# Expert stage of a five-stage kernel: the block plan carried in TensorE's registers, with one side branch per block

### What is the reference?

```python
gate_probs = softmax(x @ gate_w.T)            # 1024 tokens, E = 8 experts
top_v, top_i = top_k(gate_probs, 2)
for e in range(E):                            # H = 512, F = 2048
    h = silu(x @ w1[e] + b1[e])
    y = h @ w2[e] + b2[e]
    out = out + y * comb_w[..., e:e + 1]      # comb_w: 0 for tokens that did not pick e
```

### What does the change do?

Only TensorE's program in the expert stage changes. Two registers of TensorE hold the owner and the side of the coming block. They are filled once ahead of the loops, and then in each block behind layer 1, from the plan entry of block s+1: one load from SBUF gives the owner, and the side is the owner's parity (before, it was a second load). A block copies them and branches once on the side; each of the two bodies holds layer 1, the waits, the register loads, both groups of transposes and layer 2 with the side as a constant. The wait for the expert's second four weight pieces moves from behind the transposes to ahead of them.

```diff
-        def block(s):
+        owner_reg = e.alloc_register("ex_owner")
+        side_reg = e.alloc_register("ex_side")
+
+        def next_owner(s):
+
             x = e.value_load(plan[0:1, ds(s + PLAN_OWNER, 1)], min_val=0, max_val=E - 1)
-            side = e.value_load(plan[0:1, ds(s + PLAN_SIDE, 1)], min_val=0, max_val=1)
+            e.reg_mov(owner_reg, x)
+            e.reg_mov(side_reg, x % 2)
+
+        def both_layers(s, x, side):
+
             e.wait_ge(wlo_done, x * EX_PIECES + KD)
             e.wait_ge(xlo_done, s + 1)
-            with e.If(side < 1):
-                layer1(s, 0)
-            with e.Else():
-                layer1(s, 1)
+            layer1(s, side)
+            e.wait_ge(wlo_done, x * EX_PIECES + EX_PIECES)
+            next_owner(s + 1)
             turn_back(s)
             turn(s + 1)
-            e.wait_ge(wlo_done, x * EX_PIECES + EX_PIECES)
-            with e.If(side < 1):
-                layer2(s, 0)
+            layer2(s, side)
+
+        def block(s):
+            x = e.snap(owner_reg, min_val=0, max_val=E - 1)
+            side = e.snap(side_reg, min_val=0, max_val=1)
+            with e.If(side > 0):
+                both_layers(s, x, 1)
             with e.Else():
-                layer2(s, 1)
+                both_layers(s, x, 0)
+
+        next_owner(0)
 
         blocks(e, block)
```

### What does the profiler show before the change?

The page is one execution under the profiler, slowest core; times in us unless marked ns, Lnnn a source line. Parts: engine busy times, 40 slices in busy tenths (PEclk is TensorE's granted clock), DMA queues, the critical chain, the costliest instruction groups (busy, mean ns, idle before and its releaser), DMA issues.

```text
span 1489.0 us, 42058 instructions
## 1 busy us (share of the span) xinstructions
PE 1206.5 (81%) x16654; PEld 936.9 (63%) x16655; DVE 1007.8 (68%) x1699; ACT 768.8 (52%) x1281; POOL 331.0 (22%) x373
## 2 busy tenths in 40 slices
PE   4735799997769999855689998667999899999985
PEld 2205676764557676432345554647899899899884
DVE  3668888888788888868666765665475475575421
ACT  2226667676657767512743342425465475575421
POOL 0121223333223333512000000054121122121111
PEclk9767899999899999979699999568999999999998
DMA  4043000003100000230320000445363364363111
GB/s 145 1 157 118 12 5 5 5 4 123 58 12 5 5 5 4 101 128 16 103 91 1 0 0 0 175 146 169 132 246 134 129 246 134 134 239 131 32 24 16
DMA packets 37718, 118.82 MB, mean 80 GB/s; under 512 B 10184, under 2 KB 14280, under 8 KB 27664
## 3 DMA queue, kind: packets, MB, share of 16 engines
q1 hardware_dynamic: 32416, 107.26, 19.5%
q0 software_dynamic: 5232, 10.62, 3.6%
HBM read 104.68 MB, written 12.17 MB: 78 GB/s over the span
## 4 chain that ended last, share of the span: by engine, by line
PE 41%; issue 5%; DVE 4%; POOL 2%; ACT 2%; DMA 1%; POOLq 0%; DVEq 0%; ACTq 0%
PE banks L2369 13%; PE banks L2382 12%; PE banks L1880 6%; PE banks L1910 3%; POOL who_table L2415 1%; PE banks L2313 1%; PE banks L1936 1%; PE banks L2356 1%; PE banks L1949 1%; POOL eb_row_x L2438 1%; ACT ab_wi_hi L1749 1%; PE banks L2306 1%; PE banks L1959 1%; PE banks L2347 1%; DMA eb_xg<-un_rows,eb_row_x 0%
## 5 line engine op out<-in xcount | busy, mean ns | idle before, releaser
L2369 PE MATMUL banks<-eb_x_hi,eb_w_hi 128*128 128x96 f16 x1536 | 205.0, 209 | 50.4 <-issue 41.4
L2369 PE MATMUL banks<-eb_x_lo,eb_w_hi 128*128 128x96 f16 x1536 | 204.8, 209 | 0.0
L2369 PE MATMUL banks<-eb_x_hi,eb_w_lo 128*128 128x96 f16 x1536 | 204.6, 209 | 0.0
L2382 PE MATMUL banks<-eb_h_hi,eb_w_hi 128*128 128x96 f16 x1536 | 200.9, 207 | 2.4 <-DVE eb_h_lo L2204 2.4
L1118 PE MATMUL banks<-mb_u_hi,mb_wi_hi 128*128 (+3 forms) x1088 | 192.2, 222 | 12.5 <-ACT mb_ca L845 10.7
L2382 PE MATMUL banks<-eb_h_hi,eb_w_lo 128*128 128x96 f16 x1536 | 200.8, 207 | 0.0
L2382 PE MATMUL banks<-eb_h_lo,eb_w_hi 128*128 128x96 f16 x1536 | 200.8, 207 | 0.0
L1118 PE MATMUL banks<-mb_u_hi,mb_wi_lo 128*128 (+3 forms) x1088 | 191.9, 222 | 0.0
L1118 PE MATMUL banks<-mb_u_lo,mb_wi_hi 128*128 (+3 forms) x1088 | 191.7, 222 | 0.0
L2369 PEld LDWEIGHTS banks<-eb_x_hi,eb_w_hi 128*128 128x128 f16 x1536 | 153.1, 100 | 51.4 <-issue 51.4
L2197 DVE TENSOR_TENSOR eb_hb<-banks,eb_b 128x384 f32<-128x384 f32 x96 | 53.4, 557 | 156.7 <-PE banks L2369 154.5
(11 more groups left out here) (445 smaller groups left out, 3011.0 us busy)
## 6 DMA issues: line engine op xcount, KB each, us to landing
eb_raw<-e_w SPq DMA_DIRECT2D x64, 1024.0 KB, 6.7
mb_ring<-m_in_w SPq DMA_DIRECT2D x8, 1072.0 KB, 5.7
ab_raw<-a_in_w SPq DMA_DIRECT2D x4, 1154.0 KB, 9.1
mb_ring<-m_out_w SPq DMA_DIRECT2D x4, 1024.0 KB, 5.6
xcm<-x_cm SPq DMA_DIRECT2D x4, 512.0 KB, 5.1
t_res<-x_tm SPq DMA_DIRECT2D x1, 2048.0 KB, 9.5
t_kept<-t_res SPq DMA_DIRECT2D x8, 256.0 KB, 2.0
mb_wi_hi<-t_kept SPq DMA_DIRECT2D x1, 2048.0 KB, 8.7
```

The lines of the kernel that those rows point to most:

```text
L2369: o = e.matmul(ps[:, j, c * ROWS:(c + 1) * ROWS], a[:, side, k, f * P:(f + 1) * P], b[:, k, :], start=(k == 0 and m == 0), stop=(k == KD - ...
L2382: o = e.matmul(ps[:, 5, k * ROWS:(k + 1) * ROWS], a[:, side, KD + j, c * D + k * P:c * D + (k + 1) * P], b[:, j, c * ROWS:(c + 1) * ROWS], ...
```

### What were the times without the change?

| | before |
|---|---|
| median of 3 runs | 1490.76 us |
| profiled execution, its own time | 1490.81 us |
| its span in the profile | 1489.0 us |
| TensorE matmuls busy, whole span | 1206.5 us (81%) |
| VectorE busy, whole span | 1007.8 us (68%) |
| ScalarE busy, whole span | 768.8 us (52%) |
| 1250 to 1300 us, in the expert stage: TensorE / VectorE / ScalarE busy | 44.88 / 29.64 / 27.23 us of 50 |
| granted TensorE clock in that stretch | 1.00 |

### Faster or slower?

The kernel now needs 1.6% less time.

The changed kernel takes 1466.98 us (median of 4 runs, 1466.52 to 1468.78), against 1490.33 us before (median of 4, 1488.72 to 1492.66). The ratio is 0.9844, with a 95% interval of 0.9827 to 0.9861: 1.6% faster, 23.4 us. The ratios in this document are those on record; the quotients of the medians differ from them by up to 0.0015.

The account below looks back on a forecast made before the run. TensorE was taken to bound the kernel where the change acts. A gain of 0.75 us a block over 24 blocks gives 18 us, so 1490.8 less 18 gives 1473 us, between 1459 and 1491.

Parts of the forecast that it names:

- The gap is loads more than jump and branch: Before layer 1 at each block's start: the two register loads, estimated at 0.6 us each, make most of the 1.75 us.
- The sequencer's lead is used twice: Middle and end of a block: the load kept follows layer 1's queued matmuls, 0.45 us uncovered before the transposes; block gains 0.75 us.
- Dropping the second branch gives nothing: Ahead of layer 2: TensorE's sequencer runs ahead by more than such a jump costs, so dropping this branch alone gains nothing.
- Multiplying by 24 blocks: Whole expert stage: 0.75 us gained in each of 24 blocks gives 18 us, with no other engine close enough to take it back.
- The way to the other side: Middle load stalls the transposes, start keeps its gap (jump, longer code's fetch): 0.5 us more a block, 1503 us; slower 0.13.

### Why was the prediction right, and where its terms were off?

The forecast was 1473 us (1459 to 1491), faster with a chance of 0.73; 1466.98 us was measured, 23.4 us less than before instead of 18.

**Main cause.** TensorE bounds the expert stage, and before each repeated block it stood still for 1.4 to 1.9 us, for the most part because its sequencer loaded two registers from SBUF, one after the other, between the last matmul of one block and the first of the next. The change removes one load and puts the other behind layer 1's matmuls, where most of it runs while those still run. Over the last eleven blocks of the first loop a block went from 18.90 to 17.94 us. Taking only the second load away gave 0.58 us of these 0.96 us; carrying the other in registers, with two branches kept, 0.33 us more (18.32 to 17.99 us); the merged branch the last 0.05 us. Loading the side again in the middle of the changed kernel cost 0.72 us a block and 12.8 us in all.

**The gap is loads more than jump and branch: right.** The prediction put each load at 0.6 us of the 1.75 us, as an estimate. Taking one away saved 0.58 us a block. Its other figure, 1.9 us as the mean of 22 gaps, holds two stops of 5.4 and 2.6 us on first passes through the code; over the eleven steady blocks the mean was 1.63 us.

**The sequencer's lead is used twice: right, and mis-sized at the block's start.** The prediction left 0.45 us of the remaining load uncovered before the transposes; 0.27 to 0.30 us were measured, with 0.17 us of lost overlap in the transposes behind it, so this term was met. At the block's start the sum left 0.55 us (1.75 less two loads of 0.6); 0.03 to 0.46 us were measured, 0.22 us on average. With both loads gone from there the start lost 1.41 of its 1.63 us, and not 1.2. So a block gained 0.96 us in place of 0.75. By the Trainium skill, "Perfetto Trace Analysis", section "Tensor Engine Instruction (MATMUL, LD_WEIGHTS)", the sequencer pushes a matmul into a wait queue and is then ready for the next instruction. By that rule register work behind matmuls is hidden up to what is queued, and this trace agrees: the load behind layer 1 started at 1179.2 us and the matmuls ahead of it ended at 1179.90 us.

**Dropping the second branch gives nothing: right for the steady block, not for the first pass.** With both loads left at the block's start, the kernel with merged branches took 0.9987 of the time before (0.9966 to 1.0007). With carried registers, two branches took 1470.75 us where one took 1467.90 us on the same chip. The intervals overlap, so that this term (about 3 us) is likely and not proven. The prediction read the one wait ahead of layer 2 in the kernel before, 2.4 us, as a wait for VectorE, as the profile lists it. The trace shows another cause: VectorE's instruction ended at 1441.6 us, but the second branch ran until 1442.2 us, and layer 2 began at 1442.5 us. That branch (L2401) between 1438 and 1444 us:

```profile
L2401 PEldq COMPARE_BRANCH  x1: 3325/3325/3325, 1438.9 to 1438.9; - x1
```

So the second branch did show a gap, once, where the second loop's code ran for the first time.

**Multiplying by 24 blocks: too many.** Nothing was gained up to the second block's transposes. Before, TensorE waited there 2.4 us for the gathered rows; after, 10.8 us. The wait before the change, and the chain of waits after it:

```profile
PE banks L2347 <- DMA eb_xg<-un_rows,eb_row_x: 2.4, 1, 2.4
```

```profile
1028.30 7.00 DMA eb_xg<-un_rows,eb_row_x
1035.30 0.14 issue
1035.43 0.87 PE banks L2347 x4
```

Before, the same transposes began at 1035.56 us. GpSimd issues the gather, and the change does not speed it up: in all eight traces, block 3 began between 1044.8 and 1047.8 us, whatever the edit. The whole difference of the spans (24.3 us) arose behind this point, in 22 blocks.

**How the terms add up.** The sum was 24 times 0.75, or 18 us. With 22 blocks at 0.96 us it is 21.1 us. Another 1.6 us comes from one place in the trace before: there the layer 1 that began at 1160.26 us, behind a wait of 2.2 us that is put down to VectorE's splitting of the weights, took 9.91 instead of 8.33 us, once; the granted clock from 1150 to 1200 us was 0.97. No other trace has such a block in the first loop's steady part, and whether the change removed it or it was chance is not shown. The last 1.6 us belong mostly to the two blocks of the second loop and what follows them, which took 4.1 us less (69.2 instead of 73.3 us from the transposes of block 22 to the end) where two blocks at 0.96 give 1.9. There the first passes through the code cause stops of several us, and one trace of each kernel does not divide them further. Counting two blocks too many worked against the gain per block that was put too low; so far the closeness of the forecast is luck.

**The way to the other side did not come about.** The prediction's case for a slower kernel, 1503 us, was that the load behind layer 1 would cost 0.5 us there, while the gap at the block's start stayed, because it was the jump and the fetch of longer code. The first half nearly came about: 0.44 to 0.47 us in the middle. The second did not: the gap at the start fell from 1.63 to 0.22 us.

### What carries over to other kernels?

Where the bounding engine idles at a loop's edge with nothing to wait for ("issue"), ask the trace for the lines of its register loads and branches: their starts tell how long the row of sequencer work is and how much of it lies behind running work. Put such work behind a long stretch of queued instructions, split over several such places, and no more in each than the sequencer's lead covers: here one load in the middle left a stop of 0.27 us, and a second one made it 0.69 us longer. A value that follows from another (here the side from the owner) was cheaper computed than loaded, by 0.58 us a block.

### What did the runs show of the hardware?

A register load from SBUF on TensorE lasted 0.30 us by its own record, and cost the engine 0.58 us a block at the loop's edge and 0.72 us in the middle once the lead was used up.

The side branch of the changed kernel and the jump from the end of its first body over the second share one line. In 1050 to 1400 us of the trace after the change they lasted 0.08 to 0.22 us (ns min/median/max):

```profile
L2412 PEldq COMPARE_BRANCH  x28: 77/176/218, 1063.5 to 1386.5; - x28
```

Before and behind this stretch, 980 to 1050 us and 1400 to 1489 us, one of them in each lasted near 3.9 us:

```profile
L2412 PEldq COMPARE_BRANCH  x3: 213/215/3895, 987.3 to 1045.6; - x3
```

```profile
L2412 PEldq COMPARE_BRANCH  x5: 77/176/3848, 1403.7 to 1446.1; - x5
```

In these two stretches the first and the second loop's copies of the block are first entered. The long one at 987.3 us jumps to the second body, and the one at 1421.9 us jumps from the end of the first body over the second. Going straight on into a first body that had not run before took no such time: that branch lasted 77 ns at 1063.5 us in the first loop and at 1404.6 us in the second. During the long branch at 1421.9 us the only transfer of the core's DMA engines was one of 16 KB on the queue for instructions (the window 1421.8 to 1425.8 us):

```profile
q8 instruction: 1, 0.02, 2.3%
```

That the instructions had first to be fetched there agrees with this transfer, but it stays an inference: six more transfers of this queue (q8) fell between 1050 and 1400 us without such a stop, and no run took the fetch alone away.

Such a stop also costs something behind it. After the 4.15 us in which TensorE stood still, the granted clock was 0.50 from 1427 to 1431 us, the lower of its two levels (1.2 and 2.4 GHz), where it had been 1.00 ahead of the stop; that layer 1 took 10.64 instead of 8.33 us. For a design it means that code written out once for each of two loops met a stop of this kind in each of them.
